# Second routing of a macaron block: rows scattered to expert slots by GpSimd instead of listed and gathered

**Profile.** How to read it: one execution, slowest core, us unless ns; L and a number is a source line. 1 busy time by engine, 2 the same in 40 slices (tenths; PEclk the granted TensorE clock), 3 DMA queues, 4 the chain that set the end, 5 groups by cost and what they waited for, 6 DMA issues and landing times. The chain is left out here.

```text
span 1750.1 us, 33067 instructions
## 1 busy us (share of the span) xinstructions
PE 1498.0 (86%) x11100; PEld 1403.5 (80%) x11101; DVE 1148.3 (66%) x3084; ACT 694.1 (40%) x1348; POOL 929.8 (53%) x923
## 2 busy tenths in 40 slices
PE   4885999999999908999999999949988978878882
PEld 4663999999999907888888888839987868877882
DVE  4998666666677536688888888666645554545541
ACT  3431433444444314545445455414433333333331
POOL 2444633333344062445643653157787777777776
PEclk9995999999999959999999999969999998899996
DMA  4430644444454152435344432126565555555544
GB/s 157 151 110 31 177 129 122 144 147 120 138 150 131 50 165 88 137 105 167 92 129 123 145 94 85 54 60 153 100 126 101 97 104 114 108 98 101 98 78 55
DMA packets 161858, 198.49 MB, mean 113 GB/s; under 512 B 22752, under 2 KB 138976, under 8 KB 161760
## 3 DMA queue, kind: packets, MB, share of 16 engines
q0 software_dynamic: 44544, 81.04, 23.1%
q1 hardware_dynamic: 117216, 116.16, 20.6%
HBM read 119.69 MB, written 77.46 MB: 113 GB/s over the span
## 5 line engine op out<-in xcount | busy, mean ns | idle before, releaser
L803 POOL DMA_INDIRECT m_xg<-rows,m_gidx x320 | 335.1, 1047 | 287.6 <-ACT m_yo L988 194.8
L938 PE MATMUL psum<-m_w2h,m_hh 128*128 128x256 f32 x1092 | 310.8, 285 | 0.3
L938 PE MATMUL psum<-m_w2l,m_hh 128*128 128x256 f32 x1092 | 308.9, 283 | 0.0
L938 PE MATMUL psum<-m_w2h,m_hl 128*128 128x256 f32 x1092 | 308.7, 283 | 0.0
L814 POOL DMA_INDIRECT out<-m_yo,m_sidx x160 | 268.5, 1678 | 58.5 <-issue 42.7
L1011 DVE TENSOR_TENSOR m_xl<-psum,m_xh 128x512 fp32r<-128x512 f32 x160 | 110.6, 691 | 266.1 <-ACT m_xh L970 265.6
L978 ACT ACTIVATE m_h<-psum 128x512 f32<-128x512 f32 x320 | 189.1, 599 | 226.2 <-PE psum L911 224.2
L911 PE MATMUL psum<-m_xh,m_w1h 128*128 128x256 f32 (+1 forms) x1112 | 244.5, 303 | 0.0
L911 PE MATMUL psum<-m_xl,m_w1h 128*128 128x256 f32 (+1 forms) x1112 | 232.7, 292 | 0.0
L1023 DVE TENSOR_TENSOR m_hl<-m_h,m_hh 128x512 fp32r<-128x512 f32 x320 | 223.8, 699 | 11.0
L911 PE MATMUL psum<-m_xh,m_w1l 128*128 128x256 f32 (+1 forms) x1112 | 230.8, 290 | 0.0
(11 more groups left out here) (218 smaller groups left out, 3086.2 us busy)
## 6 DMA issues: line engine op xcount, KB each, us to landing
y<-m_yo SPq DMA_DIRECT2D x80, 256.0 KB, 2.2
raw<-w SPq DMA_DIRECT2D x32, 512.0 KB, 5.2
m_raw<-w SPq DMA_DIRECT2D x32, 512.0 KB, 4.9
r_xc<-x SPq DMA_DIRECT2D x16, 512.0 KB, 4.1
rows<-r_xn SPq DMA_DIRECT2D x8, 1024.0 KB, 7.1
at_xa<-x SPq DMA_DIRECT2D x16, 512.0 KB, 4.9
x<-at_xa SPq DMA_DIRECT2D x16, 512.0 KB, 3.1
at_xr<-x SPq DMA_DIRECT2D x16, 512.0 KB, 7.0
```

The lines of the kernel that those rows point to most:

```text
L803: pool.indirect_dma_start(xg[b][:, t, :], None, rows[:, :], bass.IndirectOffsetOnAxis(gidx[j // GPE][:, k:k + 1], axis=0),).then_inc(gathe ...
L938: last = pe.matmul(out, a[p][:, f, t * P:(t + 1) * P], b[w][:, f, :], start=(n == 0), stop=(n == 3 * FC - 1))
```

**Old kernel.**

| what | value |
|---|---|
| time, median of 3 | 1757.99 us |
| profiled execution, its own time | 1751.85 us |
| span of the profile | 1750.1 us |
| TensorE (PE) busy | 1498.0 us, 86% |
| VectorE (DVE) busy | 1148.3 us, 66% |
| ScalarE (ACT) busy | 694.1 us, 40% |
| GpSimd (POOL) busy | 929.8 us, 53% |
| mean granted TensorE clock | 0.936 |

**Computes.**

```python
def ffn(x, gate_w, w1, w2):            # x: 8192 rows of 256, 16 experts, top 2
    probs = sigmoid(x @ gate_w.T)
    top_vals, sel = top_k(probs, 2)
    weights = top_vals / (top_vals.sum(-1) + 1e-6)
    ranks = position of each pick among the picks of its expert
    valid = ranks < 1280               # capacity
    slot = where(valid, sel * 1280 + ranks, 16 * 1280)
    padded = zeros.at[slot].set(repeat(x, 2))
    h = gelu(padded @ w1)              # 256 -> 512, per expert
    out = (h @ w2)[slot]               # 512 -> 256
    return sum over the two picks of where(valid, out, 0) * weights

x = x + 0.5 * ffn(layernorm(x))
x = x + attention(layernorm(x))        # 8 batches of 1024, causal, one head of 256
x = x + 0.5 * ffn(layernorm(x))
```

**Change tried.** The rows of the second routing no longer go to memory in token order. GpSimd writes gates and the token number behind each normalized row (288 numbers in all) and scatters the row to its two expert slots, 16 indirect DMAs a batch, in the attention body of two batches later; picks beyond the capacity go to rows behind the slots. The one-hots, the list matmuls and the list are left out in the second routing. In m2 SyncE loads the groups plainly and GpSimd only scatter-adds, by the token number that came with the row. During m1 SyncE writes empty rows (zeros and a spare token number) to all slots. The rows of the second routing have two buffers. The core of the diff:

```diff
-ROW = D + E
+ROW = 288
+TOKEN = D + E
...
+            pool.iota(lost_i[:], [[P, PICKS]], base=NSLOT, channel_multiplier=1).then_inc(iotas, 1)
...
+            self.xn = [sb("xn", [P, TPC, D], F32)] * 2
+        else:
+            self.xn = [sb(f"xn{q}", [P, TPC, ROW], F32) for q in range(2)]
...
-            after(act, self.xn_out, c * 16)
+            if self.picks:
+                after(act, self.xn_out, c * 16)
+            elif c > 1:
+                act.wait_ge(self.sent[c % 2], c // 2 * 16 * PICKS)
...
-        after(pool, self.gate_out, c * 16)
         stand_alone(pool, self.s)
-        pool.tensor_tensor(self.gate[:], self.gt[:, 0], self.gt[:, 1], ALU.add).then_inc(self.gate_ok, 1)
+        pool.tensor_tensor(self.xn_of(c)[:, :, D:TOKEN], self.gt[:, 0], self.gt[:, 1], ALU.add)
+        pool.tensor_scalar(self.xn_of(c)[:, :, TOKEN:TOKEN + 1].bitcast(U32), self.s.token[:].unsqueeze(2),
+                           float(c * SEQ - 1), None, ALU.add).then_inc(self.gate_ok, 1)
+    def pool_send(self, pool, c):
+        pool.wait_ge(self.gate_ok, c + 1)
+        pool.wait_ge(self.padded, 2)
+        pool.wait_ge(self.chain, c * self.CHAIN + self.CHAIN)
+        pool.wait_ge(self.normed, (c + 1) * TPC)
+        for g in range(PICKS):
+            k, j = g // TPC, g % TPC
+            pool.indirect_dma_start(
+                self.rows[:, :], bass.IndirectOffsetOnAxis(self.to_slot[:, g:g + 1], axis=0),
+                self.xn_of(c)[:, j, :], None,
+            ).then_inc(self.sent[c % 2], 16)
...
+        if not self.picks:
+            link(dve.scalar_tensor_tensor(self.at_slot[:], self.idf[:], float(CAP), self.rank[:], ALU.mult, ALU.add))
+            link(dve.scalar_tensor_tensor(self.at_slot[:], self.over[:], 1000.0, self.at_slot[:], ALU.mult, ALU.add))
+            for q in range(2):
+                after(dve, self.sent[q], (c + 1 - q) // 2 * 16 * PICKS)
+            link(dve.tensor_tensor(self.to_slot[:], self.at_slot[:].rearrange("p k j -> p (k j)"), s.lost[:], ALU.min))
+            assert self.links == self.CHAIN
+            return
...
+        per_group = 16 * GRP if stream is None else 16
+        first = stream is None
+        if first:
+            gidx = [sb(f"gidx{i}", [P, half], U32) for i in range(2)]
+            empty = sb("empty", [P, TPE, ROW], F32)
...
-                def step(i):
-                    load(i * 2, 0)
-                    load(i * 2 + 1, 1)
+                def take(i, j):
+                    after(sp, scattered[j % NYO], (i * 2 + j // NYO + 1 - NXG // NYO) * 16 * GRP)
+                    sp.dma_start(xg[j % NXG][:], rows[bass.ds((i * PAIR + j) * GT, GT), :].rearrange(
+                        "(t p) d -> p t d", p=P)).then_inc(gathered[j % NXG], 16)
+                def clear(e):
+                    sp.dma_start(s.rows[bass.ds(e * CAP, CAP), :].rearrange("(t p) d -> p t d", p=P),
+                                 empty[:]).then_inc(emptied, 16)
...
                 def body(i):
                     for j in range(PAIR):
-                        store(i, j)
+                        if first:
+                            store(i, j)
+                        else:
+                            ahead(i, j, AHEAD, take)
+                        if j % GPE == 2 and first:
+                            clear(i * 2 + j // GPE)
                         if j == 0 and i is not end:
                             load(i * 2 + 2, 0)
                         if j == GPE and i is not end:
                             load(i * 2 + 3, 1)
...
-                sp.wait_ge(gathered[1], 16 * GRP)
-                load(1, 1)
-                if stream is None:
+                if first:
+                    sp.wait_ge(gathered[1], 16 * GRP)
+                    load(1, 1)
+                    sp.wait_ge(blank, 1)
                     in_turn(sp, 0, end, body)
                     for q in scattered:
                         sp.wait_ge(q, 16 * NPAIR * PAIR // NYO)
+                    sp.wait_ge(emptied, 16 * E)
                 else:
-                    with sp.Fori(1, NPAIR) as i:
-                        step(i)
+                    for j in range(2):
+                        take(0, j)
+                    load(1, 1)
+                    for j in range(2, AHEAD):
+                        take(0, j)
+                    in_turn(sp, 0, end, body)
...
                         pool.indirect_dma_start(
                             stream[:, :],
-                            bass.IndirectOffsetOnAxis(sidx[j // GPE][:, k:k + 1], axis=0),
+                            bass.IndirectOffsetOnAxis(xg[j % NXG][:, t, TOKEN:TOKEN + 1].bitcast(U32), axis=0),
                             yo[b][:, t, :], None, compute_op=ALU.add,
                         ).then_inc(scattered[b], 16)
...
-                def scatter_columns(i, w):
+                def scatters_landed(i, w):
 
                     for q in scattered:
                         after(pool, q, (i * 2 + w) * 16 * GRP)
-                    pool.tensor_copy(sidx[w][:], s.scatter_idx[:, bass.ds((i * 2 + w) * half, half)]).then_inc(sidx_ok, 1)
-                    pool.wait_ge(sidx_ok, i * 2 + w + 1)
 
                 def body(i):
                     for j in range(PAIR):
-
+                        if not first:
+                            if j % GPE == 0:
+                                scatters_landed(i, j // GPE)
+                            scatter(i, j)
+                            continue
                         if (j + AHEAD) % PAIR == GPE and (i is not end or j + AHEAD < PAIR):
                             gather_columns(i + (j + AHEAD) // PAIR, 1)
                         if (j + AHEAD) % PAIR == 0 and i is not end:
                             gather_columns(i + 1, 0)
                         ahead(i, j, AHEAD, gather)
-                        if stream is not None:
-                            if j % GPE == 0:
-                                scatter_columns(i, j // GPE)
-                            scatter(i, j)
-
-                gather_columns(0, 0)
-                for j in range(AHEAD):
-                    if j == GPE:
-                        gather_columns(0, 1)
-                    gather(0, j)
+                if first:
+                    gather_columns(0, 0)
+                    for j in range(AHEAD):
+                        if j == GPE:
+                            gather_columns(0, 1)
+                        gather(0, j)
+                    pool.memset(empty[:, :, 0:TOKEN], 0.0)
+                    pool.memset(empty[:, :, TOKEN + 1:ROW], 0.0)
+                    pool.tensor_scalar(empty[:, :, TOKEN:TOKEN + 1].bitcast(U32), s.spare[:, 0:TPE].unsqueeze(2), -1.0,
+                                       None, ALU.add).then_inc(blank, 1)
...
-                    if routed(b):
-                        r.store_rows(sp, b - 1)
                     store_x2(b, 0)
                     if b < end:
                         load_xr(b + 1, 0)
                     if b < end - 1:
                         load_xa(b + 2)
-                    if routed(b):
-                        r.store_gates(sp, b - 1)
...
                         r.pool_scale(pool, b - 1)
                     if b < end:
                         gather_y(b + 1, 1)
+                    if b > 1:
+                        r.pool_send(pool, b - 2)
                     bias(b, 1)
-                    if b is not end:
+                    if b < end:
                         scale(b + 1)
                         bias(b + 1, 0)
                     else:
                         r.pool_scale(pool, b)
+                    if b < end - 1:
+                        gather_y(b + 2, 0)
                     if routed(b):
                         r.pool_gates(pool, b - 1)
-                        r.pool_onehots(pool, b - 1)
-                    if b < end - 1:
-                        gather_y(b + 2, 0)
 
                 gather_y(0, 0)
                 gather_y(0, 1)
-                gather_y(1, 0)
                 scale(0)
                 pool.wait_ge(w_in, 16 * 3)
                 bias(0, 0)
+                gather_y(1, 0)
+                for q in range(2):
+                    pool.memset(r.xn[q][:, :, TOKEN + 1:ROW], 0.0).then_inc(r.padded, 1)
                 bodies(pool, body)
+                r.pool_send(pool, end - 1)
                 r.pool_gates(pool, end)
-                r.pool_onehots(pool, end)
+                r.pool_send(pool, end)
+                for q in range(2):
+                    pool.wait_ge(r.sent[q], CHUNKS // 2 * 16 * PICKS)
...
-                        if listed_in(b) and i == 0:
-                            r.pe_list(pe, b - 2)
...
-                        if listed_in(b) and u < 3:
-                            r.dve_onehots(dve, b - 2, range(2 + 2 * u, 4 + 2 * u))
...
-                        if listed_in(b) and i == 0:
-                            r.dve_list(dve, b - 2)
...
-                r.dve_onehots(dve, end)
-                r.dve_list(dve, end)
```

(87 more changed lines are left out.)

**Forecast.** It took GpSimd, not TensorE, to set the pace of the second expert stage. Sum: 1758 - 120 (that stage) + 30 (attention batches) + 17 (attention stage's end) = 1685 us; predicted 1688 us, range 1642 to 1742.

**Outcome.** The edit saved 2.7% of the run time.

The changed kernel takes 1709.2 us (median of 4 runs, 1707.7 to 1709.7) against 1757.4 us before: ratio 0.9726, 95% interval 0.9709 to 0.9743, 48 us less. The forecast was 1688 us with a range of 1642 to 1742.

The account below looks back on a forecast made before the run.

Parts of the forecast that it names:

- The gain in the second expert stage: Second expert stage without gathers on GpSimd: 448 us plus some 8 us for the last scatter-adds, 120 us less than 576.
- The price of one row scatter: Each row scatter on GpSimd priced like a y gather: 0.95 us plus 0.3 us, so 20 us a batch.
- The other side: Row scatters cost 1.6 us, 30 us a batch; batches and end stretch, clears crowd gathers: about 1775 us; slower given 0.09.
- The attention batches: Attention stage: 16 row scatters ahead of bias and norm factors delay the factors in five batches, +30 us net.
- The 15 us: Attention stage: time given back by the dropped list matmuls (2 us a batch) and the earlier start, some 15 us.
- The 45 us: Attention stage: norm factors ready near 952 instead of 942, about 9 us late in five batches, 45 us.
- The end of the attention stage: Last two batches' scatters run one after the other, landing near 1190, where gathers began at 1171 before: +17 us.
- The clears in the first expert stage: First expert stage: writing empty rows to the slots hides in idle DMA time (share 0.43), at no cost.

**Why the prediction was right on the whole, and where it was not.**

Main cause. The second expert stage was paced by what GpSimd issues in order, a gather and a scatter-add for each tile of 128 rows. Taking the gathers off it took the stage from 573.4 to 452.5 us, TensorE being busy for 433 of them. That it was the issue, and not the landing of gathered rows, is shown by gathers put back in their old place with nobody waiting for them: with them the stage took 573.2 us again, GpSimd issuing all through it. The net gain is 48 us and not 120 for two reasons. The row scatters that replace the list were put ahead of the bias and the norm factors in GpSimd's order, and both are waited for: the attention batches took 463.7 us instead of 409.9, and 401.6 with the same scatters moved into GpSimd's idle stretches. And the second experts' first loads wait for the last batch's scatters: 61.2 us at the stage's end instead of 38.9.

- **The gain in the second expert stage: 120 us forecast, 121 measured.** The step was: the work of the first expert stage (448 us) plus some 8 us. It held: two scatter-adds of 1.64 us a group leave GpSimd idle for 194 us there.
- **The price of one row scatter: 0.95 us and 0.3 us of issue forecast, 0.98 and 0.3 measured.** The other side, that it would cost 1.6 us like a scatter-add, did not come.
- **The attention batches: +30 us forecast, +54 measured. This is the term that was mis-sized.** The mechanism was right: the scatters end late, and bias and norm factors behind them. With the same 16 scatters split over GpSimd's idle stretches, five between bias and factors, three behind the factors, eight behind the next bias, the kernel took 1644.7 us instead of 1709.2, and four of five batches 58 to 59 us instead of 72 (one took 64.8). The sum was five batches late by 9 us each, 45 us, less 15 us given back with the list. The 15 us were about right: the batch that has neither scatters nor list took 58.5 us, and those with the list 60.7 to 61.3, which makes 14 us in five batches. The 45 us were wrong: against 58.5 us the five batches lost nearly 14 us each, 69 us in all (against before, 11 each). Two things made the lateness too small. First, the y gathers were taken to end some 3.5 us earlier without the one-hots; they wait for VectorE to free their buffers, 6.5 us, and end 19.4 us behind the routing statistics instead of 21.1 before. So the factors are ready 45 us behind those statistics in the changed kernel and 33 us before: 12 us late and not 9. Second, the wait has an echo, which the sum left out: TensorE waits up to 9.9 us and then works at a granted clock of 0.50 (1.2 GHz of 2.4) for some 5 us. That is an estimated 2.5 us lost, half of those 5 us. The Trainium skill names just these two levels (TensorE: Matmul & The Clock Gate, What's actually happening). The windows agree with 0.50 and 1.00.
- **Which of the two held the batch, the late bias or the late factors: both.** With the bias moved ahead of the scatters and the factors left behind them, the time was 1711.1 us and TensorE's longest wait 9.6 us, now for rows normalized with the late factors. Mending one of two waits that end within 3 us of each other gave nothing. The sum had priced the factors alone; the bias, which started 21 us behind the routing statistics before, started 40 us behind them.
- **The end of the attention stage: +17 us forecast, +22 measured.** The order was right, the two runs of scatters one behind the other. What the first run costs is only what sticks out: with 1 of its 16 scatters left, the stretch fell by 6.6 us and not 20. The 5 us too many lie behind the last run: from the end of its issue to the first load of the second experts it took 8.6 us (1242.0 to 1250.6), and the sum had 4.
- **The clears in the first expert stage: taken as free.** The stage ended some 3 us later at a DMA share of 0.58 instead of 0.43. No run had the clears alone, so that they cost these 3 us is not shown.

**What to carry to other kernels.**

Work added to an engine that runs in order is priced by what stands behind it, not by its length or by the engine's busy share: look in the timeline for stretches where that engine waits, and cut the new work to fit them. The same 20 us of scatters a batch cost nearly 14 us in one piece. Cut into three, they cost less than 1 us in four of five batches, and the fifth was 6 us longer. Where an engine issues for a stage, keep on it only what no other engine can issue, and put what can be issued early ahead of a wait for landings: the order of gathers and that wait alone was worth 36 us in the second expert stage (608.9 against 573.2 us, one run each).

**What the runs showed of the hardware.**

- An indirect DMA costs GpSimd 0.98 us (a plain scatter of 128 rows of 1152 bytes, as a gather of y rows), and 1.64 us when it adds, each with 0.3 us between two.
- A VectorE operation can stand still while GpSimd runs one. The combine of 128x256 numbers, both inputs in SBUF, 0.48 us in the middle, took 2.48 us beside a GpSimd bias of 2.38 us (with one scatter a batch); a VectorE operation on 128x128 numbers with one input in SBUF, 0.23 us elsewhere, took 2.37 us beside another. The Trainium skill states an exclusive lock on a shared pair of ports, held for the whole instruction (SBUF — State Buffer, SBUF: two separate sides). The 2.48 us agree. With the scatters split one combine took 3.29 us, more than the one bias beside it (2.35 us) and its own 0.48; it had begun 0.65 us ahead of the bias, while GpSimd issued a gather, and what held it beyond the bias no run shows.
- With one scatter a batch, a TensorE wait of 2.7 us was followed by ten us at a mean clock of 0.52; with the scatters split, a wait of 1.0 us in the same place was followed by none, and one of 5.7 us by a clock of 0.50. The kernel with less work (one scatter a batch) took 25 us more than the one with all of it; that these dips are the reason is read from the traces and not shown by a run.
